# Two layer norms applied by ScalarE as affine activations instead of by VectorE

**Profile.** The page is one execution under the profiler, slowest core; times in us unless marked ns, Lnnn a source line. Parts: engine busy times, 40 slices in busy tenths (PEclk is TensorE's granted clock), DMA queues, the critical chain, the costliest instruction groups (busy, mean ns, idle before and its releaser), DMA issues.

```text
span 1572.8 us, 24679 instructions
## 1 busy us (share of the span) xinstructions
PE 1502.0 (96%) x7644; PEld 1136.6 (72%) x7644; DVE 1276.2 (81%) x2125; ACT 1043.2 (66%) x1686; POOL 828.1 (53%) x689
## 2 busy tenths in 40 slices
PE   5688999999999999999999999999999999999987
PEld 4456777777777777777777777777777777777765
DVE  6768888888888888888888888888888888888873
ACT  4357776666777666777666677766667776666752
POOL 3444555565455555555555555555554555565440
PEclk9999999999999999999999999999999999999999
DMA  4110011111111111111111111111111011111001
GB/s 115 34 40 28 28 55 40 53 53 40 45 35 53 40 53 53 40 40 40 53 40 53 53 40 40 40 53 40 53 53 40 27 53 41 53 53 44 23 27 41
DMA packets 23958, 71.13 MB, mean 45 GB/s; under 512 B 3712, under 2 KB 7296, under 8 KB 23936
## 3 DMA queue, kind: packets, MB, share of 16 engines
q1 hardware_dynamic: 22208, 69.28, 12.8%
q10 hardware_dynamic: 1728, 1.57, 0.4%
HBM read 54.07 MB, written 16.78 MB: 45 GB/s over the span
## 4 chain that ended last, share of the span: by engine, by line
PE 78%; DVE 8%; ACT 5%; POOL 4%; issue 4%; DMA 1%; SPq 0%; POOLq 0%; DVEq 0%
PE ob L396 12%; PE tb L349 6%; PE tb L340 6%; PE yb L236 6%; PE yb L238 6%; PE yb L237 6%; PE kl L236 3%; PE kl L238 3%; PE kl L237 3%; PE ob L238 3%; PE ob L236 3%; PE ql L238 3%; PE ql L236 3%; PE ql L237 3%; PE ob L237 3%
## 5 line engine op out<-in xcount | busy, mean ns | idle before, releaser
L878 POOL TENSOR_TENSOR qs<-qs,q_rz 128x512 f32<-128x512 f32 x256 | 267.8, 1046 | 392.6 <-DVE q_rz L722 391.9
L536 ACT ACTIVATE qs<-qs 128x512 f32<-128x512 f32 x256 | 162.7, 635 | 226.1 <-DVE qs L712 225.5
L531 ACT CAST qT_hi<-tb 128x512 fp32r<-128x512 f32 x256 | 150.7, 589 | 155.9 <-PE tb L340 155.9
L396 PE MATMUL ob<-kT,cT 128*128 128x512 f32 x512 | 240.3, 593 | 0.8 <-ACT o L565 0.8
L236 PE MATMUL yb<-wT_hi,xT_hi 128*128 128x512 f32 x504 | 219.8, 436 | 1.3 <-DVE x1b L752 0.8
L238 PE MATMUL yb<-wT_hi,xT_lo 128*128 128x512 f32 x504 | 200.3, 397 | 0.0
L237 PE MATMUL yb<-wT_lo,xT_hi 128*128 128x512 f32 x504 | 198.7, 394 | 0.0
L732 DVE TENSOR_REDUCE k_nmax<-kl 128x1 f32<-128x1024 f32 x128 | 155.8, 1217 | 44.3 <-PE kl L238 44.3
L712 DVE TENSOR_TENSOR qs<-ql,q_max 128x512 f32<-128x512 f32 x256 | 176.3, 689 | 0.0
L727 DVE TENSOR_TENSOR qT_lo<-tb,qT_hi 128x512 fp32r<-128x512 f32 x256 | 171.4, 670 | 3.9 <-ACT qT_hi L531 3.9
L718 DVE TENSOR_REDUCE q_rz<-qs 128x8 f32<-128x512 f32 x256 | 172.1, 672 | 2.8 <-ACT qs L536 2.7
(11 more groups left out here) (113 smaller groups left out, 3395.0 us busy)
## 6 DMA issues: line engine op xcount, KB each, us to landing
cx<-in_ctx_dram SPq DMA_DIRECT2D x32, 512.0 KB, 3.3
xa<-in_x_dram SPq DMA_DIRECT2D x32, 512.0 KB, 3.3
xr<-in_x_dram SPq DMA_DIRECT2D x32, 512.0 KB, 3.3
out_dram<-x1b SPq DMA_DIRECT2D x32, 512.0 KB, 2.6
xr<-in_L_ffn_weight_q_dram ACTq DMA_DIRECT2D x12, 128.0 KB, 2.1
bias_bc<-in_L_ffn_bias_dram SPq DMA_DIRECT2D x1, 512.0 KB, 4.9
xr<-in_L_ffn_weight_q_dram SPq DMA_DIRECT2D x4, 128.0 KB, 5.7
kT<-in_L_xattn_Wk_dram SPq DMA_DIRECT2D x1, 256.0 KB, 3.0
```

The lines of the kernel that those rows point to most:

```text
L396: mm = pe.matmul(ob[:], cT[:, c, :], kT[:, c, :], start=(c == 0), stop=(c == NC - 1))
L536: nc.scalar.activation(qs[:, i % 4, :], qs[:, i % 4, :], ACT.Exp).then_inc(q_exp, 1)
L878: nc.gpsimd.tensor_tensor(v, v, q_rz[:, i % 4, :].unsqueeze(2).to_broadcast([P, HEADS, DH]), ALU.mult).then_inc(q_scaled, 1)
```

**Old kernel.**

- median time: 1574.07 us
- profiled execution: its own time / its span: 1574.48 us / 1572.8 us
- granted TensorE clock, mean: 0.99
- TensorE matmul busy: 1502.0 us (96%)
- VectorE busy: 1276.2 us (81%)
- ScalarE busy: 1043.2 us (66%)
- GpSimd busy: 828.1 us (53%)
- VectorE waits for the load of `xa` before its statistics: 19.3 us in 30 waits
- TensorE matmul waits for `sq_lo` from GpSimd: 12.4 us in 32 waits

**Computes.**

```python
def _layernorm(x, axis=-1, eps=1e-05):
    m = jnp.mean(x, axis=axis, keepdims=True)
    v = jnp.var(x, axis=axis, keepdims=True)
    return (x - m) / jnp.sqrt(v + eps)
...
    qh = softmax(Wq @ q, over d) * SCALE         # 8 heads of 64
    kh = softmax(Wk @ k, over n)
    context = einsum('bhdn,bhen->bhde', kh, Wv @ v)
    out = Wo @ einsum('bhde,bhdn->bhen', context, qh) + bo
    out = out / max(sqrt(sum(out * out, axis=1)), 1e-12) * g * sqrt(128)
...
x = x + xattn(_layernorm(x), ctx, ctx)
x = x + _layernorm(x) @ dequantize_4bit(weight_q4).T + bias
```

**Patch.** ScalarE writes the normalised values as `Identity(scale * x + bias)`, with scale `rs` and bias `nm = -mean * rs`. For the first norm it does so twice per half from the raw `xa`: once into `xn_hi` (in place of the copy) and once into `xa` itself; GpSimd's `xn_lo` waits for both. For the second norm it writes `nrm` in slot 7 after `leave_out`. GpSimd gets two more 128 x 1 instructions per norm. VectorE's `normalise_x` and its write of `nrm` go.

```diff
@@ ScalarE
 def split_xn(half, delay):
     h = slice(half * HALF, (half + 1) * HALF)
-    wait(act, xn_done, 2, t, delay, half + 1)
+    wait(act, nm1_done, 1, t, delay, 1)
     wait(act, q_logits, 8, t, delay - 1, 4 * half + 4)
-    nc.scalar.copy(xn_hi[:, h], xa[:, h]).then_inc(xn_hi_done, 1)
+    nc.scalar.activation(xn_hi[:, h], xa[:, h], ACT.Identity, bias=nm1[:, 0:1], scale=rs1[:]
+                         ).then_inc(xn_hi_done, 1)
+    nc.scalar.activation(xa[:, h], xa[:, h], ACT.Identity, bias=nm1[:, 0:1], scale=rs1[:]
+                         ).then_inc(xn_done, 1)
+
+def normalise_x1(delay):
+    wait(act, nm2_done, 1, t, delay, 1)
+    nc.scalar.activation(nrm[:], xr[:], ACT.Identity, bias=nm2[:, 0:1],
+                         scale=rs2[:]).then_inc(xn1_done, 1)
...
     if i == 7 and q:
         leave_out(0, 0)
+    if i == 7 and tail:
+        normalise_x1(-1)
@@ VectorE
-def normalise_x(half, delay):
-    h = slice(half * HALF, (half + 1) * HALF)
-    wait(dve, rs1_done, 1, t, delay, 1)
-    nc.vector.tensor_scalar(xa[:, h], xa[:, h], mv1[:, 0:1], rs1[:], ALU.subtract, ALU.mult
-                            ).then_inc(xn_done, 1)
...
-    if i == 7 and tail:
-        wait(dve, rs2_done, 1, t, -1, 1)
-        nc.vector.tensor_scalar(nrm[:], xr[:], mv2[:, 0:1], rs2[:], ALU.subtract, ALU.mult
-                                ).then_inc(xn1_done, 1)
...
-    if i == 0 and q:
-        normalise_x(1, 0)
...
-    if i == 4 and keys:
-        normalise_x(0, 1)
@@ GpSimd
 def lo_xn(half, delay):
     h = slice(half * HALF, (half + 1) * HALF)
     wait(pool, xn_hi_done, 2, t, delay, half + 1)
+    wait(pool, xn_done, 2, t, delay, half + 1)
     nc.gpsimd.tensor_tensor(xn_lo[:, h], xa[:, h], xn_hi[:, h], ALU.subtract).then_inc(xn_lo_done, 1)
...
 # deviation
     wait(pool, ve_done, 1, t, delay, 1)
+    nc.gpsimd.tensor_tensor(nm[:, 0:1], mv[:, 0:1], nm1[:, 1:2], ALU.mult).then_inc(neg_set, 1)
     nc.gpsimd.tensor_tensor(rs[:], ve[:], pow_half[:], ALU.pow).then_inc(rs_done, 1)
+    wait(pool, rs_done, 1, t, delay, 1)
+    wait(pool, neg_set, 1, t, delay, 1)
+    nc.gpsimd.tensor_tensor(nm[:, 0:1], nm[:, 0:1], rs[:], ALU.mult).then_inc(nm_done, 1)
```

More of the change, by code:

```diff
@@ L140, in build @@
         k_sum8, k_rz = sb("k_sum8", [P, JC]), sb("k_rz", [P, JC])
-        st1, mv1, ve1, rs1 = sb("st1", [P, 12]), sb("mv1", [P, 2]), sb("ve1", [P, 1]), sb("rs1", [P, 1])
-        st2, mv2, ve2, rs2 = sb("st2", [P, 12]), sb("mv2", [P, 2]), sb("ve2", [P, 1]), sb("rs2", [P, 1])
+        st1, mv1, ve1, rs1 = sb("st1", [P, 12]), sb("mv1", [P, 4]), sb("ve1", [P, 1]), sb("rs1", [P, 1])
+        st2, mv2, ve2, rs2 = sb("st2", [P, 12]), sb("mv2", [P, 4]), sb("ve2", [P, 1]), sb("rs2", [P, 1])
+        nm1, nm2 = mv1[:, 2:4], mv2[:, 2:4]
         raw = kT
@@ L185, in build @@
         q_scaled, xn_lo_done, c_lo_done, a_lo_done, sq_lo_done = sem("q_scaled"), sem("xn_lo_done"), sem("c_lo_done"), sem("a_lo_done"), sem("sq_lo_done")
+        nm1_done, nm2_done, neg1_set, neg2_set = sem("nm1_done"), sem("nm2_done"), sem("neg1_set"), sem("neg2_set")
         ve1_done, rs1_done, ve2_done, rs2_done, newton, x1_done, x1b_done = (
@@ L661, in _ @@
             nc.vector.memset(eps_c[:], LN_EPS).then_inc(ones_set, 1)
-            dve.wait_ge(ones_set, 3)
+            nc.vector.memset(nm1[:, 1:2], -1.0).then_inc(ones_set, 1)
+            dve.wait_ge(ones_set, 4)
             nc.vector.tensor_copy(ones_r[:], ones_f).then_inc(smalls_set, 1)
@@ L800, in iteration @@
                         dve.sem_inc(st_seen, 1)
-                        nc.vector.bn_aggr(mv2[:], st2[:]).then_inc(mv2_done, 1)
-                    if i == 7 and tail:
-                        wait(dve, rs2_done, 1, t, -1, 1)
-                        nc.vector.tensor_scalar(nrm[:], xr[:], mv2[:, 0:1], rs2[:], ALU.subtract, ALU.mult
-                                                ).then_inc(xn1_done, 1)
+                        nc.vector.bn_aggr(mv2[:, 0:2], st2[:]).then_inc(mv2_done, 1)
                     if i == 0 and live(t, -3):
                         finish(1, -3)
-                    if i == 0 and q:
-                        normalise_x(1, 0)
                     if i == 0 and feed:
@@ L826, in iteration @@
                         dve.sem_inc(st_seen, 1)
-                        nc.vector.bn_aggr(mv1[:], st1[:]).then_inc(mv1_done, 1)
+                        nc.vector.bn_aggr(mv1[:, 0:2], st1[:]).then_inc(mv1_done, 1)
                     if i == 1 and q:
@@ L858, in _ @@
         def _(pool):
-            pool.wait_ge(ones_set, 3)
+            pool.wait_ge(ones_set, 4)
             nc.gpsimd.affine_select(out=ident[:], in_=ones_f, compare_op=ALU.is_equal, fill=0.0, base=0,
@@ L888, in lo_squares, with deviation @@
                     nc.gpsimd.tensor_tensor(sq_lo[:], sq[:], sq_hi[:], ALU.subtract).then_inc(sq_lo_done, 1)
-                def deviation(delay, mv_done, mv, ve_done, ve, rs_done, rs):
+                def deviation(delay, mv_done, mv, ve_done, ve, rs_done, rs, neg_set, nm_done, nm):
                     wait(pool, mv_done, 1, t, delay, 1)
@@ L919, in iteration @@
                     if i == 2 and keys:
-                        deviation(1, mv1_done, mv1, ve1_done, ve1, rs1_done, rs1)
+                        deviation(1, mv1_done, mv1, ve1_done, ve1, rs1_done, rs1, neg1_set, nm1_done, nm1)
                     if i == 3 and q:
@@ L930, in iteration @@
                     if i == 7 and tail:
-                        deviation(-1, mv2_done, mv2, ve2_done, ve2, rs2_done, rs2)
+                        deviation(-1, mv2_done, mv2, ve2_done, ve2, rs2_done, rs2, neg2_set, nm2_done, nm2)
             pipeline(pool, iteration, -1)
```

**Outcome.** New time over old: 1.0575, so slower.

| | before | after |
|---|---|---|
| median time | 1573.85 us | 1663.78 us |
| profiled execution: its own time / its span | 1574.48 / 1572.8 us | 1667.65 / 1665.5 us |
| granted TensorE clock, mean | 0.99 | 0.975 |
| TensorE matmul waits for `sq_lo` | 12.4 us in 32 | 79.5 us in 31 |
| VectorE waits for the load of `xa` | 19.3 us in 30 | 46.0 us in 30 |

The kernel became slower: 1.0575 times the time before, 95% interval 1.0557 to 1.0594, or 90 us.

The account below looks back on a forecast made before the run. The prediction took TensorE to bound the kernel, its matmuls busy for 96% of the span; 1574 us plus 21 for the delayed chain plus 1 for the second norm gave 1596, stated as 1595 us, range 1584 to 1603.

Parts of the forecast that it names:

- the step that turned the delay into TensorE's loss: Along the chain to the sum of squares: delay passes on without slack, about 0.7 us in some 30 iterations, 21 us.
- The place where TensorE loses: Before the sum of squares in slot 3: TensorE's one stand-still per steady iteration, 0.30 us, ending a chain the change lengthens.
- The second pass: ScalarE's write of xa between xn_hi and xn_lo: 0.62 us, plus up to 0.1 us for per-partition scale and bias.
- The clock stays as it was: TensorE's granted clock: the prediction gave 0.99 and put no term for a change into its sum.
- What VectorE saves there: VectorE before its statistics of the next xa: the time saved is spent waiting for the same load.
- The second norm: Before TensorE's transpose at 794.52: ScalarE ends near 793.8, still in time; exposed only at the last batch, about 1 us.
- The way to the other side: Slack at ScalarE's exponential absorbs the delay: 1574 us, or 1570 if pipeline filling shortens; chances same 0.07, faster 0.06.

**Why the prediction was wrong on the size.**

The prediction was 1595 us (1584 to 1603); measured were 1663.78 us. The direction and the place were right; the size was not, because the step that turned the delay into TensorE's loss was wrong. (Its own sum gives 1596 us, not 1595; that changes nothing.)

The chain in question runs once per iteration: ScalarE rounds half of the first norm (`xn_hi`), GpSimd makes its low part (`xn_lo`), the next input tile `xa` is loaded, VectorE takes its statistics, multiplies four key sums per partition by a constant and prepares the queries, ScalarE takes their exponential and squares the attention output, GpSimd makes the low part of the squares (`sq_lo`), and TensorE sums the squares.

The main cause: the new ScalarE pass makes the load of `xa` 1.0 us late, and that lets VectorE's 128x4 multiply of the key sums run into GpSimd's 128x1024 add `x1b` (residual plus bias), which holds it for 1.96 us instead of 0.55 at the median. TensorE then stands still for 2.65 us per iteration instead of 0.30, and its granted clock falls at some of these stand-stills (22.5 us of longer matmuls in all). With that multiply taken out alone the changed kernel took 1595.75 us; with the GpSimd add moved alone, 1596.92 us. That these times lie so close to the forecast does not confirm its terms: there the load is still 1.0 us late, not 0.7, but the multiply is gone or takes 0.15 us, less than the 0.55 us of before.

- *The place where TensorE loses is the wait before the sum of squares, at the end of this chain.* Right: that wait grew from 12.4 to 79.5 us. With half 1 of the first norm given back to VectorE, which takes the new pass out of this chain, the kernel took 1574.68 us, against 1574.43 us for the kernel before in the same rounds.
- *The second pass costs 0.62 us and up to 0.1 us for scale and bias.* Too small. A pass took 0.80 us, and the first one, a plain copy before, grew from 0.62 to 0.81 us; `xn_lo` began 0.97 us later. The trace before had the price in a ScalarE pass of the same size with a scale and a bias per partition, 788 ns in the mean (in us and ns: busy in total, mean of one):

```profile
L565 ACT ACTIVATE o<-ob,bg_neg,g_neg 128x512 f32<-128x512 f32 x64 | 50.5, 788 | 0.0
```

  "ScalarE: Activation LUTs" of the Trainium skill, section "What ACT_TABLE_LOAD costs", gives 186 ns plus 0.833 ns per element, and about 93 ns for each pointer operand: 799 ns, as an estimate, for 512 elements with two of them. The traces agree: 804 ns at the median for the write of `xa` after the change.
- *"So TensorE loses about 0.7 us in each of some 30 iterations: 21 us."* This is the step that failed. It took the chain as one that passes a delay on one to one, with no slack beyond some hundredths of a microsecond. The delay is 0.99 us where VectorE starts the statistics of `xa` and 2.38 us where it ends the multiply. VectorE and GpSimd don't run these two instructions side by side: the multiply ends when the GpSimd instruction beside it ends, within 0.03 us, before and after the change. What counts is which GpSimd instruction it meets. GpSimd runs two of 2.4 us right behind each other, `c_lo` (the low part of the context tile) and `x1b`. Before, the multiply met the last half microsecond of `c_lo`, and a small delay only shortened its stay there, to 290 ns at the median with a load 0.3 us late: that was slack. 1.0 us later it missed the change from one to the other and met most of `x1b`. The row that told so was in the trace before: 549 ns at the median for a multiply that also ran in 150 ns.
- "SBUF — State Buffer" of the Trainium skill, section "Who interferes with whom", says that VectorE in a mode that uses both its ports and GpSimd exclude each other for a whole instruction, and names `tensor_scalar` among the operations that can enter it. The runs agree: the multiply took 152 ns at the median with the add moved away, 1963 ns with it.
- *The clock stays as it was.* Not said, but taken for granted in the sum. With the multiply taken out, where TensorE stands still for 0.7 to 1.2 us per iteration, the granted clock is 1.00 from 130 to 1530 us. With 2.65 us it fell to 0.50 in 13 of 29 iterations, which are longer by 1.6 or 2.8 us, and the same matmuls were busy 22.5 us longer in all.
- *What VectorE saves there is spent waiting for the load.* Right: its wait for `xa` grew from 19.3 to 46.0 us.
- *The second norm ends in time on ScalarE, about 1 us exposed at the last batch.* Right for the steady iteration, where it ends 0.76 us before the transpose that reads it; TensorE's waits for it grew from 4.8 to 6.6 us in all, 1.8 where 1 was allowed.
- *The way to the other side, that slack at ScalarE's exponential absorbs the delay.* It didn't: the delay reached the sum of squares in full. But a delay of 0.3 us is absorbed nearly, ahead of the exponential, by the slack at the multiply: with the second pass of half 1 left out the kernel took 1576.12 us.

That ScalarE's busy time grew by as much as the kernel's time (89.8 and 89.9 us) is chance. With the multiply taken out of VectorE's list ScalarE was as busy, and 68 us of the loss were gone.

**What to carry to other kernels.**

Before a delay is added along a chain, look at each small instruction on it whose time varies between its occurrences: a 150 ns instruction that shows 549 ns is waiting inside its busy time, and what it waits for may have a next, longer piece. Between VectorE and GpSimd, ask which instruction of the other engine stands there after the shift, not only how long the shift is. Moving one GpSimd add out of the way, or folding one tiny VectorE multiply into a neighbour, gave back three quarters of this loss; the rest goes with the late load itself, since TensorE's wait before the sum of squares was then still 19 to 21 us longer in all than before the change.

**What the runs showed of the hardware that was not expected.**

- A VectorE `tensor_scalar` of 128x4 elements took 0.15 us alone and 1.96 us beside a 128x1024 GpSimd add; the profile counts all of it as VectorE busy, with no idle time and no releaser.
- Like stand-stills of TensorE had unlike effects: after one of 2.66 us the granted clock fell to 0.50, after the next of 2.65 us it stayed at 1.00. It fell in 13 of 29 iterations, and these lasted 1.6 or 2.8 us longer than the others.
- A 128x512 ScalarE pass took 0.62 us as a copy and 0.80 us with scale and bias from memory; 128x1024 took 1.24 us, where VectorE took 0.81 us.
